# Eight products of the constant tile in the gate's stretch of a two-layer gated cross-attention kernel

### What is the reference?

```python
x = x + tanh(g_xattn[0]) * L0_xattn(layernorm(x), ctx)      # 16 heads of 8
x = x + tanh(g_ffn[0]) * L0_ffn(layernorm(x))               # gate + 16 experts
x = x + tanh(g_xattn[1]) * L1_xattn(layernorm(x), ctx)
x = x + tanh(g_ffn[1]) * L1_ffn(layernorm(x))

def L0_ffn(x2):
    s = sigmoid(x2 @ Wg.T)                 # T x 16
    # best 2 of 4 groups by their maxima, then best 4 experts of those
    w = s[chosen] / sum(s[chosen]) * 2.5
    for e in range(16):
        h = silu(x2 @ W1[e].T + b1[e]) * (x2 @ W3[e].T + b3[e])
        y = y + (h @ W2[e].T + b2[e]) * w[:, e]
    return y
```

### What was edited?

Four products of the constant tile, into bank 1, stand ahead of the gate's scores of the first half, and four, into bank 0, ahead of the turn of its weights. Each four has a wait ahead of it that the helper behind it had already made, so that the bank is free.

```diff
--- before.py
+++ after.py
@@ -710,8 +710,12 @@
                     pe_.wait_ge(max_done, NG)
                     norm_turn(2, 0)
                 if step == STEP_N2 + 5:
+                    pe_.wait_ge(wf_evac, 2)
+                    keep_busy(4, 1)
                     gate_scores(0)
                 if step == STEP_N2 + 10:
+                    pe_.wait_ge(low_done, 1)
+                    keep_busy(4, 0)
                     turn_weights(0)
 
                 j = step
```

### What does the profiler show before the change?

One profiled execution on the slowest core, in us unless ns is written; L12 is line 12 of the kernel. 1 busy time (PEld: TensorE's weight loads), 2 busy tenths in 40 slices (PEclk: granted clock), 3 DMA queues, 4 the chain that ended last, 5 costly groups with the idle time before them and its releaser, 6 DMA issues.

```text
span 184.8 us, 3229 instructions
## 1 busy us (share of the span) xinstructions
PE 164.3 (89%) x1050; PEld 104.6 (57%) x1050; DVE 128.5 (70%) x336; ACT 94.2 (51%) x186; POOL 86.3 (47%) x89
## 2 busy tenths in 40 slices
PE   7657998898898959999999999999999999678973
PEld 2212545444465525535788767778888878355632
DVE  6674489888885892226668798866697767499951
ACT  3235257777776514232456855556646475625230
POOL 8245020499937970223455364646658554132110
PEclk9996999999999555555799999999999999969985
DMA  4967714554430000322133233173434410000011
GB/s 136 297 172 202 200 36 108 150 187 136 129 90 1 4 0 23 98 59 57 60 87 123 78 119 108 34 202 127 126 112 128 133 60 4 0 0 0 0 57 57
DMA packets 12175, 17.08 MB, mean 92 GB/s; under 512 B 1744, under 2 KB 7008, under 8 KB 12160
## 3 DMA queue, kind: packets, MB, share of 16 engines
q1 hardware_dynamic: 12160, 16.89, 31.3%
HBM read 13.09 MB, written 0.59 MB: 74 GB/s over the span
## 4 chain that ended last, share of the span: by engine, by line
PE 57%; DVE 22%; ACT 6%; issue 5%; POOL 3%; DMA 3%; SPq 1%; POOLq 0%; DVEq 0%; ACTq 0%
PE ps L703 8%; PE ps L705 7%; PE ps L704 7%; PE ps L730 4%; DMA x<-x 3%; PE ps L773 3%; POOL stage L433 3%; PE ps L823 3%; PE ps L826 3%; PE ps L824 3%; DVE ps L1047 2%; PE ps L682 2%; PE ps L651 2%; DVE xn L956 2%; DVE negm L1111 2%
## 5 line engine op out<-in xcount | busy, mean ns | idle before, releaser
L433 POOL TENSOR_TENSOR stage<-stage,web_sb 128x512 f32<-128x512 f32 x32 | 41.3, 1292 | 45.1 <-ACT stage L513 32.3
L1039 DVE TENSOR_TENSOR hl<-ps,hh 128x512 fp32r<-128x512 f32 x32 | 22.1, 691 | 19.5 <-ACT hh L502 19.2
L513 ACT ACTIVATE stage<-ps,bcol 128x512 f32<-128x512 f32 x32 | 22.0, 688 | 19.0 <-PE ps L705 17.4
L703 PE MATMUL ps<-xh,wh 128*128 128x512 f32 x64 | 29.4, 459 | 0.5 <-DVE hl L1039 0.4
L502 ACT ACTIVATE hh<-ps 128x512 fp32r<-128x512 f32 x32 | 19.1, 597 | 17.2 <-DVE ps L1047 16.9
L705 PE MATMUL ps<-xh,wl 128*128 128x512 f32 x64 | 27.1, 424 | 0.0
L704 PE MATMUL ps<-xl,wh 128*128 128x512 f32 x64 | 27.0, 422 | 0.0
L1111 DVE TENSOR_REDUCE negm<-ps 128x4 f32<-128x512 f32 x32 | 21.5, 683 | 7.8 <-PE ps L730 7.2
L1047 DVE SCALAR_TENSOR_TENSOR ps<-ps,bcol,stage 128x512 f32<-128x512 f32 x32 | 24.1, 754 | 2.7 <-POOL stage L433 2.6
L535 ACT ACTIVATE pe<-ps 128x512 f32<-128x512 f32 x32 | 19.0, 596 | 7.2 <-PE ps L757 5.7
L378 POOL TENSOR_TENSOR rstd<-var_eps,minus_half 128x4 f32<-128x4 f32 (+1 forms) x10 | 8.9, 891 | 23.1 <-DVE var_eps L951 23.1
(11 more groups left out here) (135 smaller groups left out, 264.9 us busy)
## 6 DMA issues: line engine op xcount, KB each, us to landing
web_sb<-web_dram SPq DMA_DIRECT2D x30, 256.0 KB, 3.3
w_raw<-w_big SPq DMA_DIRECT2D x4, 576.0 KB, 3.9
ks<-parts SPq DMA_DIRECT2D x12, 128.0 KB, 2.4
qs<-parts SPq DMA_DIRECT2D x12, 128.0 KB, 2.4
w_raw<-w_big SPq DMA_DIRECT2D x2, 384.0 KB, 4.4
wb<-w_b SPq DMA_DIRECT2D x1, 528.0 KB, 6.7
x<-x SPq DMA_DIRECT2D x2, 256.0 KB, 4.4
ctx_sb<-ctx_t SPq DMA_DIRECT2D x2, 256.0 KB, 5.3
```

What stands on the lines that cost most here:

```text
L433: pool.tensor_tensor(sw[:, u % SRING, :], sw[:, u % SRING, :], web[:, u % WEB, :], ALU.mult).then_inc(sw_done, 1)
L513: act.activation(sw[:, u % SRING, :], ps[:, a_bank(u), :], ACT.Silu, bias=bcol[:, u % E, 0:1]).then_inc(s_done, 1)
L703: pe_.matmul(ps[:, bank, :], wh[:, e, cols], xh[:, half(h)], start=True, stop=False)
L1039: dve.tensor_tensor(hl[:, u % HRING, :], ps[:, c_bank(u), :], hh[:, u % HRING, :].bitcast(F32), ALU.subtract).then_inc(lo_done, 1)
```

### What were the times without the change?

| | us |
|---|---|
| median of 3 runs | 185.11 (184.99 to 186.15) |
| the profiled execution's own time | 186.62 |
| span of the profile | 184.8 |
| TensorE busy | 164.3 (89%) |
| VectorE busy | 128.5 (70%) |
| mean granted TensorE clock | 0.883 |

### What was expected?

It took TensorE's low clock, from about 60 to 90.5 us, as the bound: at most 9.3 us saved, perhaps 2.5 us taken back, about 6.8 us left, 185.1 - 6.8 = 178.3 us, range 175.5 to 185.8 us.

### Faster or slower?

The edit saved 3.6% of the run time.

| | before | after |
|---|---|---|
| first comparison, median (range), executions | 185.05 us (184.84 to 186.15), 4 | 178.99 us (177.74 to 185.15), 4 |
| ratio, 95% interval | | 0.964 (0.957 to 0.971) |
| repeat on another occasion, median (range), executions | 182.97 us (180.61 to 186.34), 31 | 178.99 us (177.71 to 181.03), 10 |
| ratio, 95% interval | | 0.985 (0.980 to 0.991) |
| mean of every execution of this study | 183.15 us, 52 | 179.72 us, 14 |

Faster, by 6.1 us between the first medians and by 3.4 us between the means of all executions; the ratio of the repeat puts it at 1.5%, clear of no change but under 2%.

A forecast was written before the change was run, and what follows sets the result against it.

The forecast's parts named there:

- The clock, not the instruction count, is what matters here: From about 60 to 90.5 us TensorE's clock is low; a 128x512 product takes 0.43 us, against 0.23 us at full clock.
- the three waits that the prediction counts in the low stretch: Between about 60 and 90.5 us TensorE stands still for ScalarE's xn_t, then VectorE's x and wts; the last lasts 1.57 us.
- the rivals of mere occupancy and of the order of the queue: All eight at 16 rows: gain comes from TensorE not idling, or its queue order; 178 to 180 us, no chance given.
- The eight cost 0 to 0.4 us by themselves: First four: 0.9 us, the length of their idle gap; last four: 1.7 us at low clock against 1.57 us idle.
- The first four, ahead of the gate's scores, do not hold the clock throughout: Ahead of the gate's scores: a faster TensorE would only wait longer for x at 66.36 us.
- The last four, ahead of the turn of the weights, bring it back by about 70 us: TensorE works almost without a hole from 66.4 to 70.3 us; 20 us to 90.5 us shrink by at most 9.3 us.
- About 2.5 us are taken back by the other engines: SiLU, the weighting and VectorE's share of each expert do not follow TensorE's clock and take back perhaps 2.5 us.
- The sum, 6.8 us: Whole kernel: about 6.8 us remain of the at most 9.3 us saved, 185.1 - 6.8 = 178.3 us.
- The way to the other side: Late four leave clock low, push turn back 0.3 us, later stretch loses clock about 2 us: 187.3 us; slower 0.10.

### Why was the prediction right?

The main cause of the measured gain is the four products ahead of the turn of the weights. They are products over all 128 rows, placed where TensorE had stood idle, and with them its clock comes back from 1.2 to 2.4 GHz, in many executions, before the experts start rather than in the midst of them. With those four alone the kernel took 179.82 us on average (10 executions), with all eight 179.72 us (14), with the four ahead of the gate alone 184.46 us (10), and without any 183.15 us (52). With all eight in the queue, and only the rows of the four ahead of the turn cut from 128 to 16, it took 183.21 us (12).

- **The clock, not the instruction count, is what matters here: right.** In the profiled kernel before it was low from 59.8 to 90.5 us, in the one after from 64.6 to 68.0 us. (Of the three waits that the prediction counts in the low stretch, the one for ScalarE's `xn_t`, 0.91 us, ends 0.7 us ahead of it.) The stretch from the turn of the weights to the experts' first product down took 21.05 us before and 12.19 us after. With all eight products cut to 16 of 128 rows, of the same duration and in the same place, the profiled execution took 21.05 us for it again, and the mean of 11 was 182.87 us. In the kernels with all eight in the queue 13 of 20 executions are under 180 us where the four ahead of the turn have all rows, and none of 23 where they have 16. That rules out the rivals of mere occupancy and of the order of the queue.
- **The eight cost 0 to 0.4 us by themselves: right.** The first four: in two executions without an early dip of the clock the gate's scores start at 57.27 us without them and at 57.37 us with them. The last four: from the start of the gate's scores to that of the turn it takes 10.07 us before, 10.09 us after, 10.24 us in the profile with 16 rows. That is 0.1 to 0.3 us in all.
- **The first four, ahead of the gate's scores, do not hold the clock throughout, since TensorE then waits longer for VectorE's x: right.** That wait went from 0.51 to 2.86 us, and the clock fell at its end. VectorE's chain of small operations does not follow that clock (from the start of the gate's scores to VectorE's x it takes 6.78 us before and 6.76 us after), so the faster TensorE only waited.
- **The last four, ahead of the turn of the weights, bring it back by about 70 us, saving at most 9.3 us: right in the profile** (68.0 us; 8.9 us between turn and first product down), but not in every execution: 17 of 30 that have them are under 180 us. (That is a rough count: in one profiled execution of 180.66 us the clock was back at 71.8 us.) In a profiled execution with the last four alone (180.70 us) TensorE had no hole from 64.5 to 69.4 us, and the clock came back only at about 77 us. The Trainium skill, "TensorE: Matmul & The Clock Gate", section "What's actually happening", says that the gate's observation runs freely and does not start anew with a kernel, so that the transition moves from run to run, by about half a microsecond either way. The traces agree that it moves, but by much more: with the last four at full rows the clock came back at 68.0, 68.7, 71.8 and 77.2 us. These are one execution each of three kernels that differ in the first four alone, and of the changed kernel a second one. That the moment of observation decides which place it is was not tested.
- **About 2.5 us are taken back by the other engines: right in kind, 1.8 us in size.** From the first product down to the end TensorE is idle for 9.4 us after, beside 8.1 us before, and its first products of an expert wait for ScalarE and VectorE for 1.6 us, beside 0.4 us; VectorE leads the chain of waits with 37%. The other 0.5 us of the 1.8 is more busy time of TensorE, which no run explains.
- **The sum, 6.8 us, met the first comparison (6.1 us) but not the mean of all executions (3.4 us).** The term that was mis-sized is the length of the low stretch before. The prediction took one trace, low for 31 us, for the kernel. That trace is of 186.62 us, longer than any of the 52 executions of the kernel before. They go from 180.61 us at a mean clock of 0.935 to 186.34 us at 0.884; with only 1.2 and 2.4 GHz to choose from, that is an estimated 23 and 43 us at 1.2 GHz in the whole span. So in many of them the clock was low for a shorter time, and there was less to win; where in the kernel is not shown, for the only trace of the kernel before is that of 186.62 us. All four executions of the first comparison took 184.84 us or more, where 32 of the later 48 are under 183.2 us. That its difference came so near the 6.8 us is therefore in part luck of the baseline; whether chance or the occasion made it so high stays open.
- **The way to the other side,** a clock that the last four leave low and that is lost again later, with a time near 187 us: such a time appeared in none of the 30 executions with the last four at full rows; the longest is 185.15 us. The path itself did appear, at a lower price: in the profiled execution of 180.70 us the clock stayed low behind the last four and was lost again from 80.6 to 84.1 us.

### What carries over to other kernels?

Here filler products paid where they closed the last long hole (1.57 us) ahead of a long row of large products bound by TensorE: 3.3 us in the mean, and not in every execution. Closing an earlier hole was worth nothing, since a longer wait, set by another engine, followed. Give the filler all rows of the array, for with 16 of them it brought nothing. And take several executions before pricing a change by its clock: one trace shows one of the places where the clock may come back, and here the levels lay 5.7 us apart for one and the same kernel.

### What did the runs show of the hardware?

- Products over 16 rows, 16x512, kept TensorE busy for as long as those over 128 rows (1.88 and 1.89 us for four at the low clock), and were worth nothing to its clock: with the four ahead of the turn at 16 rows none of 23 executions was under 180 us, with them at all rows 13 of 20. The Trainium skill, "TensorE: Matmul & The Clock Gate", section "What's actually happening", says that the gate is set by how busy the engine has been recently; here TensorE was busy for 2.00 of 2.00 us at the low clock with the one kind and with the other, so the measurement decides against reading that as the busy row of a profile.
- TensorE's clock stayed at 1.2 GHz, or fell to it, without any idle time of the engine. In the profile before it had none from 72 us on, and the clock came back at 90.5 us; in those of the kernels with the four fillers ahead of the gate alone and with the four ahead of the turn alone the clock fell at about 80.7 us, with no idle time since 69.8 us. Both stretches hold products of the kernel itself over 16 of 128 rows: 6.0 us between 73.95 and 84.92 us in the first, 2.1 of the 3.2 us before the fall in the others. That fits what the filler shows of rows, but no run changed these products.
- Mean clock and time of an execution go together within one kernel: 48 executions of the kernel before, of its two later comparisons, lie at 180.6 to 182.0 us for a clock of 0.934 to 0.946, 182.8 to 183.1 for 0.908 to 0.926, 184.9 to 185.2 for 0.895 to 0.901 and 186.0 to 186.3 for 0.883 or 0.884.
